# Conv and MoE kernel: the last chunk's routing steps put in another order on four engines

### What does this kernel compute?

```python
x = x + relu(conv3x3(layernorm_c(x, 1e-6), groups=8) + bias)   # x: 16 x 16 x 16 x 128, float32
t = x.reshape(-1, 128)                                         # 4096 tokens
z = layernorm(t, 1e-5)
logits = z @ router_w.T                                        # 8 experts
topk_vals, topk_idx = top_k(logits, 2)
w = softmax(topk_vals)
# each token goes through its two experts: w_down[e] @ (silu(w_gate[e] z) * (w_up[e] z)), H = 256
out = t + w[0] * expert(topk_idx[0]) + w[1] * expert(topk_idx[1])
```

### What does the change do?

On TensorE, `rank(LAST - 1)` goes ahead of the first unit's transposes, and two filler matmuls follow these in place of one. On ScalarE, `weigh(5)` goes ahead of `copy_rows(6)`, and `weigh(6)` ahead of `copy_rows(7)` and `z_heads(0)`. On VectorE, `top_two(6)` goes ahead of `scale_gap(5)`, and `stats_t(6)` and `variance_t(6)` ahead of `write_weights(5)`; `z_tails(0)` goes behind `scale_gap(6)` and `slots(6)`. Nothing is computed differently.

```diff
@@ TensorE
             keep_warm(ps_y0, 1)
             rows_and_logits(CHUNKS - 1)
+            rank(LAST - 1)
             pe.wait_ge(w_lo_ready, E)
             pe.wait_ge(down_loaded, 16)
             pe.wait_ge(table_ready, 1)
             transpose_z(0)
-            rank(LAST - 1)
-            keep_warm(ps_y0, 1)
+            keep_warm(ps_y0, 2)
@@ ScalarE
             for n in range(CHUNKS):
-                if 2 <= n < CHUNKS - 1:
+                if n >= 2:
                     weigh(n - 2)
                 if n + 1 < CHUNKS:
                     fill_pad(n + 1, 0, 2)
                 if n >= 1:
                     copy_rows(n - 1)
-                if n == CHUNKS - 1:
-                    weigh(n - 2)
@@
+            weigh(LAST - 1)
             copy_rows(CHUNKS - 1)
             z_heads(0)
-            weigh(LAST - 1)
@@ VectorE
-                if 2 <= n < CHUNKS - 1:
+                if n >= 2:
                     top_two(n - 1)
+                    if n == CHUNKS - 1:
+                        scale_gap(n - 2)
                     stats_t(n - 1)
                     variance_t(n - 1)
+                    if n == CHUNKS - 1:
+                        write_weights(n - 2)
                     residual(n, 1)
-                    order_pair(n - 1)
-                    halve_gap(n - 1)
-                if n == CHUNKS - 1:
-                    stats_t(n - 1)
-                    variance_t(n - 1)
-                    scale_gap(n - 2)
-                    write_weights(n - 2)
-                    residual(n, 1)
-                    top_two(n - 1)
                     order_pair(n - 1)
                     halve_gap(n - 1)
                 if n == CHUNKS - 2:
                     early_table()
-            z_tails(0)
             scale_gap(LAST - 1)
             slots(LAST - 1)
+            z_tails(0)
             write_weights(LAST - 1)
```

### What does the profiler show before the change?

One profiled execution on the slowest core, in us unless ns is written; L12 is line 12 of the kernel. 1 busy time (PEld: TensorE's weight loads), 2 busy tenths in 40 slices (PEclk: granted clock), 3 DMA queues, 4 the chain that ended last, 5 costly groups with the idle time before them and its releaser, 6 DMA issues.

```text
span 189.2 us, 4669 instructions
## 1 busy us (share of the span) xinstructions
PE 176.8 (93%) x1256; PEld 156.3 (83%) x1256; DVE 121.8 (64%) x492; ACT 116.5 (62%) x252; POOL 125.7 (66%) x143
## 2 busy tenths in 40 slices
PE   6799999999998799999999999999999999999950
PEld 6566789999998677879898889989989899898850
DVE  5657998777698578975565655556555565565530
ACT  3578788887761246556756666666666766667430
POOL 6604356788876787777767747654477877777575
PEclk9879999999999969999999999999999999999996
DMA  6999960111111464536644876664225545642110
GB/s 187 297 399 388 377 189 31 32 44 49 58 45 44 94 139 94 159 102 181 177 132 133 269 145 184 178 183 121 67 61 150 149 119 155 171 113 100 53 45 30
DMA packets 22408, 26.69 MB, mean 141 GB/s; under 512 B 4064, under 2 KB 16996, under 8 KB 22384
## 3 DMA queue, kind: packets, MB, share of 16 engines
q1 hardware_dynamic: 18032, 17.72, 33.5%
q0 software_dynamic: 4064, 8.60, 13.2%
q10 hardware_dynamic: 288, 0.07, 0.2%
HBM read 16.16 MB, written 11.41 MB: 146 GB/s over the span
## 4 chain that ended last, share of the span: by engine, by line
PE 65%; POOL 12%; DVE 8%; issue 6%; DMA 4%; ACT 3%; SPq 0%; DVEq 0%
PE ps_y L461 17%; PE ps_gu L433 10%; PE ps_gu L443 9%; PE ps_gu L438 9%; PE ps_h L451 8%; POOL zsa L1082 7%; PE ps_z L422 4%; PE ps_gu L362 3%; POOL out L1104 3%; DVE wall L700 2%; DVE bn L658 2%; POOL rh L1074 2%; DMA xt<-x_rows 2%; DMA zt<-zsa 1%; DMA zsa<-zr 1%
## 5 line engine op out<-in xcount | busy, mean ns | idle before, releaser
L1091 POOL DMA_INDIRECT zsb<-zt x38 | 37.0, 974 | 19.3 <-DMA zsb<-zt 9.3
L1104 POOL DMA_INDIRECT out<-zt x38 | 37.0, 974 | 14.7 <-issue 10.1
L598 ACT ACTIVATE sg<-ps_gu,zt 128x256 f32<-128x256 f32 x76 | 36.1, 475 | 16.2 <-PE ps_gu L443 12.5
L916 DVE TENSOR_TENSOR hh<-ps_gu,sg 128x512 f32<-128x512 f32 x38 | 26.3, 691 | 28.8 <-ACT sg L598 28.7
L461 PEld LDWEIGHTS ps_y<-wall,hT 128*128 128x128 f32 x304 | 39.5, 191 | 4.8 <-issue 2.0
L461 PE MATMUL ps_y<-wall,hT 128*128 x304 | 40.3, 275 | 1.5 <-ACT hT L605 1.5
L1082 POOL DMA_INDIRECT zsa<-zr x32 | 31.7, 991 | 11.0 <-issue 7.9
L433 PE MATMUL ps_gu<-wall,z_hi 128*128 x76 | 34.2, 450 | 0.3 <-ACT z_hi L592 0.3
L924 DVE SCALAR_TENSOR_TENSOR zt<-ps_y,zt 128x128 f32<-128x128 f32 x76 | 23.2, 346 | 16.3 <-PE ps_y L461 16.3
L362 PE MATMUL ps_gu<-pad,ckw 128*128 128x128 f32 x256 | 31.7, 276 | 0.2 <-ACT pad L559 0.2
L362 PEld LDWEIGHTS ps_gu<-pad,ckw 128*128 128x128 f32 x256 | 29.9, 191 | 1.7 <-ACT pad L559 0.8
(11 more groups left out here) (158 smaller groups left out, 216.5 us busy)
## 6 DMA issues: line engine op xcount, KB each, us to landing
zt<-zsb SPq DMA_DIRECT2D x38, 131.0 KB, 2.2
zt<-zsa SPq DMA_DIRECT2D x38, 67.0 KB, 2.3
xt<-x_rows SPq DMA_DIRECT2D x8, 256.0 KB, 8.2
ew<-gate_up_w SPq DMA_DIRECT2D x8, 256.0 KB, 7.7
xp<-x_pairs SPq DMA_DIRECT2D x8, 256.0 KB, 8.9
zsb<-nulls SPq DMA_DIRECT2D x8, 131.0 KB, 3.7
ckw<-conv_k SPq DMA_DIRECT2D x2, 512.0 KB, 7.9
wall<-down_w SPq DMA_DIRECT2D x1, 1024.0 KB, 11.8
```

The costliest lines, as they stand in the source:

```text
L598: nc.scalar.activation(sg[u % 2][:, s, :], ps_gu[u % 2][:, s * N:s * N + H], ACT.Silu, scale=zt[:, u % RING, s, RSTD:RSTD + 1]).then_inc(s ...
L916: nc.vector.tensor_tensor(hh[u % 2][:], ps_gu[u % 2].rearrange("p (s c) -> p s c", s=2)[:, :, H:2 * H], sg[u % 2][:], ALU.mult).then_inc(h ...
L1091: nc.gpsimd.indirect_dma_start(zsb, bass.IndirectOffsetOnAxis(row[:, SLOT_B:SLOT_B + 1].bitcast(U32), 0), row, None, bounds_check=last_row ...
L1104: nc.gpsimd.indirect_dma_start(out, bass.IndirectOffsetOnAxis(row[:, TOKEN:TOKEN + 1].bitcast(U32), 0), row[:, ACC:ACC + P], None, bounds_ ...
```

### What were the times without the change?

| | |
|---|---|
| time, median of 3 runs | 190.96 us (190.1 to 192.6) |
| profiled execution: its time, and its span | 190.96 us, 189.2 us |
| TensorE matmul busy | 176.8 us, 93% of the span |
| VectorE, ScalarE, GpSimd busy | 121.8, 116.5, 125.7 us |
| chain that ended last, by engine | PE 65%, POOL 12%, DVE 8%, issue 6%, DMA 4%, ACT 3% |
| granted TensorE clock, slice 15 of 40 (66.2 to 71.0 us) | 0.6 of full speed; 0.9 or more in all slices from the fourth, but for this and the last |

### Did it help?

Run time went up by 1.4%.

| | before | after |
|---|---|---|
| time, median of the runs | 190.97 us (4 runs) | 194.03 us (193.68 to 194.81, 4 runs) |
| ratio | | 1.0143, 95% interval 1.0108 to 1.0178 |
| profiled execution: time, span | 190.96, 189.2 us | 193.63, 191.9 us |
| TensorE matmul busy | 176.8 us | 176.7 us |

The kernel is 3.1 us slower by the medians of four executions. The ratio, 1.4%, is that of the fast executions, of which the kernel after has 21 (median 193.84 us). The lists of three engines were changed; GpSimd's is the old one. No engine has more work: the page after, engines and granted clock, shows the busy times of before with a longer span.

The account below looks back on a forecast made before the run. TensorE was taken to set the end from unit 0's first product on, so that start counts: 190.96 + 3.2 for the later start - 0.1 for rank and filler gives 194.1 us, range 192.2 to 196.2.

Parts of the forecast that it names:

- the late start: On TensorE, unit 0's first product starts at about 69.0 us in place of 65.77, 3.2 us later.
- Finding chunk 6's experts first (`top_two`) makes chunk 5's scatters late: On VectorE, top_two(6) ahead of scale_gap(5) puts chunk 5's weights at about 63.35 us, its first scatter 2.0 us later.
- The late 1/std then holds ScalarE and with it TensorE: ScalarE takes weigh(6) ahead of copy_rows(7) and z_heads(0), so z_hi ends at 68.9 us and TensorE starts at 69.0.
- The low part of unit 0's rows, z_lo (`z_tails(0)`), placed on VectorE behind chunk 6's slots, comes just as z_hi does: On VectorE, z_tails(0) behind slots(6) is done just when ScalarE's z_hi is; no cost was given for it.
- Before, nobody on the path waited for this: Chunk 6's power on GpSimd, ending at 67.35 us in place of 65.34, held up nothing on the path before.
- Moving chunk 6's rank matmuls and the filler gives back at most 0.1 us: On TensorE ahead of unit 0, this gains at most 0.1 us, as TensorE waits there anyway.
- The clock: Granted clock of 0.6 over the first units repeats from the new start; if it rose earlier, up to 1.7 us return.
- the way to 196 us: TensorE's 3 us wait prolongs the low clock by about a unit, 1.9 us more, 196.0 us; over 2% slower: 0.35.
- The second table costs nothing more: The later scatters slip by less than the units do, so the second table adds no time.

### Why was the prediction right: the time and the place; two of its steps were off?

The forecast was 194.1 us; 194.03 was measured. The main cause of the slowdown is the order of the engines' lists: the first product of the first expert unit (unit 0) waited for a chain through chunk 6's 1/std and started 2.75 us later, with no engine having more to do. The new order has two parts, which work together. With the chunk loop's old order put back, so that chunk 5's scatters left in time, the kernel took 1.0028 times the kernel before (0.9993 to 1.0062). With the old order behind the loop put back on both ScalarE and VectorE, so that unit 0 no longer waited for chunk 6, it took 1.0073 (1.0040 to 1.0106). With the whole change it was 1.0143.

That the sum came within 0.1 us is partly luck. Its main term, the late start, was put at 3.2 us and was 2.75, of which 2.2 were left at unit 7; 0.4 came later, from nothing that was forecast. So the two profiled executions differ by 2.7 us (190.96 and 193.63) and the medians by 3.1.

**Finding chunk 6's experts first (`top_two`) makes chunk 5's scatters late: right.** It was said that chunk 5's weights would stand at 63.35 us, 2.0 later, with the scatter at 64.0. VectorE ended them at 63.34; the scatter left at 63.63. Between weights and scatter some 0.65 us had been counted (0.62 before), and it was 0.29.

**The late 1/std then holds ScalarE and with it TensorE: right.** The tanh of chunk 6, which needs that 1/std, stands in the new list ahead of z_hi, the high part of unit 0's rows. z_hi was put at 68.9 us and ended at 68.34; the first product was put at 69.0 and started at 68.58. The scatter, 0.37 earlier than counted, and the gap, tanh and 1/std copy, which ran overlapped from 67.09 to 67.50 where 0.6 was counted, make up the difference. TensorE's 2.54 us of idle time ended with z_hi. The Trainium skill, page TensorE: Matmul & The Clock Gate, section "Architectural detail: the array is 16× 32×32, not 1× 128×128", says that ScalarE and VectorE take their instructions strictly first in, first out. The trace agrees: ScalarE stood idle for 5.08 us ahead of a tanh of 128x4, with the input of the copy of chunk 7's rows ready behind it since 64.4 and that of z_hi since 65.6.

**The low part of unit 0's rows, z_lo (`z_tails(0)`), placed on VectorE behind chunk 6's slots, comes just as z_hi does: right in time** (68.40 against 68.34 us), and what it meant was left unsaid: the tie exists twice. With ScalarE's order alone put back, the first product came 2.3 us earlier, the third one, which needs z_lo, 0.3, and the time was still 1.0150 times the kernel before.

**"Before, nobody on the path waited for this": the step that failed.** It was said of chunk 6's 1/std, and it put the whole cost of its lateness on the new tie. With both ties taken away and the loop's new order left, 1.4 us (0.8 to 2.0) of loss remained. Its trace shows two ways. VectorE, whose list mixes the routing of chunks 6 and 7 with the first units' z_lo and h, waited 0.64 and 0.82 us for GpSimd, and TensorE for VectorE. And TensorE waited 1.61 us, where it was 0.29 before, for chunk 7's residual, which VectorE does later in the new order; that put unit 0's transposes and first product 0.4 to 0.5 us behind the kernel before. The prediction had no term for this second way; with the whole change the longer wait for z_hi covered it.

**Moving chunk 6's rank matmuls and the filler gives back at most 0.1 us: nothing speaks against it.** Alone on the kernel before it measured 1.0004 (0.9974 to 1.0034), an interval of 0.6 us to either side.

**The clock: right for the profiled pair, its price too high there, and the pair isn't typical.** It was said that the low clock would repeat from the new start, and that up to 1.7 us would come back if it didn't. Windows of two us of the kernel before and after, with the granted clock as the third number from the end:

```profile
64.00:66.00 2.00, 1.08 (x10) 0.91 (x11) 0.49 (x2) 0.40 (x2) 1.79 (x3) 1.00 0.52 119
66.00:68.00 2.00, 2.00 (x7) 1.60 (x7) 1.89 (x10) 1.05 (x4) 1.54 (x2) 0.52 0.80 171
68.00:70.00 2.00, 2.00 (x8) 1.45 (x6) 1.00 (x3) 0.55 (x3) 1.54 (x2) 0.63 0.41 87
70.00:72.00 2.00, 1.85 (x11) 1.26 (x9) 1.97 (x20) 1.45 (x4) 1.79 (x3) 1.00 0.82 187
```

```profile
66.00:68.00 2.00, 0.04 (x1) 0.00 (x0) 0.62 (x4) 0.71 (x4) 1.81 (x2) 1.00 0.77 155
68.00:70.00 2.00, 1.42 (x7) 1.13 (x8) 1.73 (x9) 0.76 (x4) 1.39 (x3) 0.95 0.33 82
70.00:72.00 2.00, 2.00 (x6) 1.27 (x5) 1.00 (x2) 0.79 (x3) 1.69 (x2) 0.50 0.75 170
72.00:74.00 2.00, 2.00 (x11) 1.83 (x10) 1.97 (x20) 1.32 (x3) 1.81 (x3) 0.69 0.51 104
```

Half speed, 1.2 of 2.4 GHz, moved with the start from about 66 to about 70 us and didn't last longer, so the way to 196 us that was feared didn't come. From unit 0's third product to unit 7's transposes took 19.69 us after (third product 69.14, transposes 88.83), with this stretch, and 19.23 without it in the trace of the kernel with ScalarE's order put back (68.29 and 87.52): about 0.5 us, as the first units wait for other engines as well. These are two single traces.

The executions that were not profiled show more. Their mean granted clock is on record: 0.971 to 0.983 in all 21 of the kernel after, but 0.980 to 0.997 in 30 of the 31 of the kernel before that were measured beside the later runs. The profiled execution of the kernel before had 0.972. So most of its executions spent less time at half speed than the one that the prediction read, though which stretch they lacked isn't on record, and the new order came with a lower mean clock. With ScalarE's order put back, four executions at 0.969 to 0.974 took 2.1 us more than the profiled one at 0.991. So a part of the 3.1 us may be the clock's, and its size isn't shown. Most of the loss is not: the profiled pair ran at 0.972 and 0.975 and differs by 2.7 us, and with twelve filler matmuls in place of two an execution at 0.998 was still 2.1 us over the executions of the kernel before at 0.995 to 0.997.

**The second table costs nothing more: right.** Its matmuls slipped by 2.2 us, less than the 2.75 of the start. Another 0.4 us was lost between the transposes of unit 7 and those of the last unit (88.8 us before, 89.3 after), which nothing here attributes.

### What carries over to other kernels?

In an engine's list, an early finished piece of the next stage placed behind an instruction that waits on another engine takes over that whole wait; ask of each swap what the instruction in front waits for, and follow that engine's list too. Where two engines' lists hold the same wait, putting one back gains nothing, so test the pair. A delay on an engine off the path is free only up to its margin: check the next places where the engines on the path wait for it, not the first alone. And compare the profiled execution's mean granted clock with that of the other executions before taking its slow stretches as the rule.

### What did the runs show of the hardware?

- A filler pass cost more while the clock was low. At a granted clock of 1.00, in the kernel after, 2 passes took 0.39 us and 4 took 0.61, so 0.11 for one more. In the kernel with twelve fillers the granted clock was 0.54 at 64 to 66 us and 0.60 at 66 to 68 us, and 24 passes took 3.94 us, 0.16 each. TensorE was busy in all of both windows. The fall came before the first filler, so this doesn't show that fillers fail to keep the clock up.
- A wait didn't bring the clock down at once. In the kernel after it was 1.00 at 66 to 68 us, when TensorE was idle for nearly all of it, and fell only with the products running, to 0.50 at 70 to 72 us.
- The same order doesn't always bring the same clock. With ScalarE's order put back, the profiled execution, with a wait of 1.9 us in that place, had a mean granted clock of 0.991, and the four others had 0.969 to 0.974. In the kernel with twelve fillers the six executions had 0.981 to 0.998.
